# Attention row tiles of ten queries by twelve heads, with one fp32 product that turns and mixes the heads

**Profile.** One profiled execution on the slowest core, in us unless ns is written; L12 is line 12 of the kernel. 1 busy time (PEld: TensorE's weight loads), 2 busy tenths in 40 slices (PEclk: granted clock), 3 DMA queues, 4 the chain that ended last, 5 costly groups with the idle time before them and its releaser, 6 DMA issues.

```text
span 3056.9 us, 68475 instructions
## 1 busy us (share of the span) xinstructions
PE 2693.7 (88%) x19873; PEld 2544.6 (83%) x19874; DVE 2054.4 (67%) x6572; ACT 1771.1 (58%) x4780; POOL 1724.4 (56%) x1851
## 2 busy tenths in 40 slices
PE   0122999999999999999999999996599999999998
PEld 0111999999999999999999999996488888888887
DVE  6773788888888888888888888887433333333332
ACT  0122777777777777777777777775333333333333
POOL 1377466666666666666666666653244444444444
PEclk9999999999999999999999999998799999999999
DMA  3321000000000000000000000004422222222222
GB/s 105 75 66 39 4 22 16 16 19 16 16 20 16 18 20 14 22 16 13 22 16 15 20 16 16 19 11 138 126 37 38 36 36 36 36 36 36 36 37 31
DMA packets 129961, 101.34 MB, mean 33 GB/s; under 512 B 53677, under 2 KB 118858, under 8 KB 129594
## 3 DMA queue, kind: packets, MB, share of 16 engines
q0 software_dynamic: 42032, 41.71, 8.3%
q1 hardware_dynamic: 87690, 56.62, 6.8%
HBM read 58.94 MB, written 39.05 MB: 32 GB/s over the span
## 4 chain that ended last, share of the span: by engine, by line
PE 82%; POOL 4%; DVE 4%; issue 4%; SPq 3%; DMA 2%; ACT 0%; POOLq 0%; DVEq 0%; ACTq 0%
PE bank L1027 22%; PE bank L1142 16%; PE bank L1004 15%; PE bank L1158 9%; PE bank L1013 7%; PE bank L1151 3%; SPq L411 3%; POOL xs L569 3%; PE bank L974 2%; PE bank L1037 2%; PE bank L983 1%; PE bank L991 1%; PE bank L1132 1%; PE bank L1053 1%; POOL who L662 1%
## 5 line engine op out<-in xcount | busy, mean ns | idle before, releaser
L1027 PE MATMUL bank<-p_hi,vs 88*128 88x262 f32 x3456 | 669.2, 302 | 28.4 <-DVE oT L1340 23.4
L1004 PE MATMUL bank<-kT,qh 128*128 128x262 f32 x4000 | 642.2, 291 | 14.0 <-ACT prob L816 8.3
L1004 PEld LDWEIGHTS bank<-kT,qh 128*128 128x128 f32 x4000 | 541.4, 188 | 15.1 <-issue 14.3
L823 ACT ACTIVATE p_hi<-bank 88x384 fp32r<-88x384 f32 (+1 forms) x800 | 382.0, 477 | 280.1 <-PE bank L1013 269.3
L1027 PEld LDWEIGHTS bank<-p_hi,vs 88*128 88x128 f32 x3456 | 489.6, 189 | 54.5 <-issue 46.1
L1142 PE MATMUL bank<-wgu,x_hi 128*128 x1242 | 464.8, 428 | 1.6 <-DVE x_lo L1532 1.4
L914 ACT ACTIVATE sg<-bank 128x256 f32<-128x256 f32 x414 | 159.2, 385 | 522.3 <-PE bank L1142 522.3
L816 ACT ACTIVATE prob<-bank,nmax 128x262 f32<-128x262 f32 (+1 forms) x800 | 378.9, 474 | 134.4 <-DVE nmax L1316 133.8
L1316 DVE TENSOR_REDUCE nmax<-bank 128x1 f32<-128x262 f32 (+1 forms) x800 | 338.8, 424 | 159.9 <-PE bank L1004 138.6
L1538 DVE TENSOR_TENSOR hh<-sg,bank 128x256 f32<-128x256 f32 x414 | 174.4, 421 | 402.9 <-ACT sg L914 402.9
L1327 DVE TENSOR_TENSOR p_lo<-bank,p_hi 88x384 fp32r<-88x384 f32 (+1 forms) x800 | 431.0, 539 | 2.7 <-ACT p_hi L823 2.6
(11 more groups left out here) (192 smaller groups left out, 4498.2 us busy)
## 6 DMA issues: line engine op xcount, KB each, us to landing
xe<-x SPq DMA_DIRECT2D x32, 281.2 KB
wgu<-WgT SPq DMA_DIRECT2D x8, 768.0 KB, 13.1
wgu<-WuT SPq DMA_DIRECT2D x8, 768.0 KB, 14.4
wd<-WdT SPq DMA_DIRECT2D x1, 4608.0 KB, 30.6
x_in<-xs SPq DMA_DIRECT2D x32, 133.4 KB
x_res<-xs SPq DMA_DIRECT2D x32, 132.0 KB
out<-hres SPq DMA_DIRECT2D x32, 132.0 KB
n_rows<-n SPq DMA_DIRECT2D x32, 132.0 KB
```

The lines of the kernel that those rows point to most:

```text
L823: nc.scalar.activation(p_hi[:, :, 128 * r:128 * r + n], bank[2 + at][0:TILE, 0:384].rearrange("p (t q) -> p t q", t=3)[:, :, 0:n], ACT.Cop ...
L1004: ins = pe.matmul(bank[side(odd, r)][0:n, 0:KEEP], qh[:, q, 128 * r:128 * r + n], kT[:, (4 * odd + k) * KEEP:(4 * odd + k + 1) * KEEP], st ...
L1027: ins = pe.matmul(bank[4 + j][:, 0:KEEP], vs[:, t, part], p[:, t, at], start=(n == 0 and t == 0), stop=(n == len(products) - 1 and t == 2))
```

**Old kernel.**

| | before |
|---|---|
| median of 3 runs | 3057.88 us |
| the profiled execution | 3058.79 us, span 3056.9 us |
| PE busy | 2693.7 us (88%) |
| DVE busy | 2054.4 us (67%) |
| ACT busy | 1771.1 us (58%) |
| POOL busy | 1724.4 us (56%) |

**Computes.**

```python
qkv = (x @ w_qkv + b_qkv).reshape(Bq, Nq, 3, H, D).transpose(2, 0, 3, 1, 4)
q, k, v = (qkv[0] * SCALE, qkv[1], qkv[2])
attn = jnp.einsum('bhnd,bhmd->bhnm', q, k)
attn = jnp.einsum('bhnm,hg->bgnm', attn, w_l) + b_l[None, :, None, None]
attn = jax.nn.softmax(attn, axis=-1)
attn = jnp.einsum('bhnm,hg->bgnm', attn, w_w) + b_w[None, :, None, None]
out = jnp.einsum('bhnm,bhmd->bnhd', attn, v).reshape(Bq, Nq, Cq)
return out @ w_proj + b_proj
```

**Change tried.** A score row tile now holds ten queries of all twelve heads (120 rows), so a batch has 27 tiles, the last with two queries. Instead of scaling a tile, turning it and splitting it, TensorE makes three fp32 products of the unscaled tile with a 121 x 120 matrix `wz`: the head weights `w_w` times the reciprocal sums of the rows, with `b_w` against a row of ones. So the turned tile comes out with its heads already mixed; ScalarE copies it to `pT` in fp32. The values are then one fp32 product per head, key tile and half of the queries, of 16 channels padded to 32, four heads in the four column groups of the array. `oT` has three quads of heads in place of two channel parts, so the projection takes nine products in place of six. The small weights arrive as two packed arrays in place of many small loads.

```diff
+QT = 10
+ROWS = H * QT
+RT = -(-KEEP // QT)
+SPLIT = (RT + 1) // 2
+HALVES = ((0, SPLIT, 0, SPLIT * QT), (SPLIT, RT - SPLIT, SPLIT * QT, KEEP - SPLIT * QT))
+QUAD = 4
+QUADS = H // QUAD
+COLS = 32
...
+        AV = (18, 4)
...
-            def row_scale(b, r):
-                nc.scalar.activation(prob[0:n, r % P_RING, 0:KEEP], prob[0:n, r % P_RING, 0:KEEP], ACT.Copy,
-                                     scale=rz[0:n, r:r + 1]).then_inc(prob_ready, 1)
-            def p_hi_out(b, r, at):
...
+            def p_out(b, r, at):
+                n, half = queries_of(r), half_of(r)
                 act.wait_ge(t_psum, b * RT + r + 1)
+                if r == HALVES[half][0]:
+                    wait(act, u_psum, QUADS * (2 * (b - 1) + half + 1))
+                nc.scalar.activation(pT[:, :, :, QT * r:QT * r + n],
+                                     bank[2 + at][0:TILE, 0:3 * H * n].rearrange("p (t h q) -> p t h q", t=3, h=H),
+                                     ACT.Copy).then_inc(p_ready, 1)
...
+            def mix_turn(b, r, at):
+                n = queries_of(r)
+                pe.wait_ge(wz_ready, b * RT + r + 1)
+                wait(pe, p_ready, b * RT + r - 1)
+                moving = wz[0:ROWS + 1, (b * RT + r) % Z_RING, :].rearrange("p (h q) -> p h q", h=H)[:, :, 0:n]
                 for t in range(3):
-                    ins = pe.transpose(bank[2 + at][0:TILE, 128 * t:128 * t + n], prob[0:n, r % P_RING, TILE * t:TILE * t + TILE], ident[0:n, 0:n])
+                    ins = pe.matmul(bank[2 + at][0:TILE, H * n * t:H * n * (t + 1)].rearrange("p (h q) -> p h q", h=H),
+                                    prob[0:ROWS + 1, (b * RT + r) % P_RING, TILE * t:TILE * t + TILE], moving, start=True, stop=True)
                 ins.then_inc(t_psum, 1)
...
+            def av(b, p, s, odd):
+                first, count, at, n = HALVES[p]
+                pe.wait_ge(v_ready, b + 1)
+                pe.wait_ge(p_ready, b * RT + first + count)
+                if s == 0:
+                    wait(pe, oT_ready, 2 * (b - 1) + p + 1)
+                for t in range(3):
+                    for i in range(QUAD):
+                        h = QUAD * s + i
+                        ins = pe.matmul(bank[4 + p][COLS * i:COLS * i + COLS, n * s:n * s + n], vp[:, odd, t, h, :], pT[:, t, h, at:at + n],
+                                        start=(t == 0), stop=(t == 2), tile_position=(0, COLS * i))
                 ins.then_inc(u_psum, 1)
...
-                    for k in range(2):
-                        ins = pe.matmul(dst, oT[:, k, TILE * t:TILE * t + n], wp[:, k, :], start=(k == 0), stop=(k == 1))
+                    for k in range(QUADS):
+                        ins = pe.matmul(dst, oT[:, k, TILE * t:TILE * t + n], wp[:, k, :], start=(k == 0), stop=(k == QUADS - 1))
...
-            def p_lo_out(b, r, at):
-            def accumulate(b, h, j):
...
+            def mix_scaled(b, r):
+                dve.wait_ge(rz_ready, b * RT + r + 1)
+                wait(dve, t_psum, b * RT + r - Z_RING + 1)
+                dve.tensor_scalar(wz[:, (b * RT + r) % Z_RING, :], mix, rz[:, r:r + 1], None, ALU.mult).then_inc(wz_ready, 1)
+
+            def oT_out(b, p):
+                first, count, at, n = HALVES[p]
+                dve.wait_ge(u_psum, QUADS * (2 * b + p + 1))
+                wait(dve, proj_psum, b)
+                dve.tensor_copy(oT[:, :, at:at + n], bank[4 + p][:, 0:QUADS * n].rearrange("p (k q) -> p k q", k=QUADS)).then_inc(oT_ready, 1)
```

More of the change, by code:

```diff
@@ L33 @@
 CH = C // 2
-ROWS = H * KEEP
-RT = -(-ROWS // 128)
+QT = 10
+ROWS = H * QT
+RT = -(-KEEP // QT)
+LAST = KEEP - QT * (RT - 1)
+QP = RT * QT
 P_RING = 5
+Z_RING = 4
 CA = 128
@@ L41, with queries_of, half_of, tiles_of @@
 DUP = CA + 2 * CB
[L44 to L69, removed]
-BL_ROWS = (CB, CB + 32)
+LAG_T = 3
+SPLIT = (RT + 1) // 2
+HALVES = ((0, SPLIT, 0, SPLIT * QT), (SPLIT, RT - SPLIT, SPLIT * QT, KEEP - SPLIT * QT))
+def queries_of(r):
+    return LAST if r == RT - 1 else QT
+def half_of(r):
+    return int(r >= SPLIT)
+QUAD = 4
+QUADS = H // QUAD
+COLS = 32
+GT = 7
+NG = -(-RT // GT)
+GW = GT * ROWS
+BL_ROWS = (CB, CB + 32)
+def tiles_of(g):
+    return min(GT, RT - GT * g)
+EARLY = {"w_raw": 2 * 3 * C, "bv": C}
+LATE = {"bqk": 4, "wl": 2 * H, "blr": H, "mix": ROWS, "wp": QUADS * C, "bp": C, "rw": 2 * E}
+def columns(table, name):
+    names = list(table)
+    at = sum(table[n] for n in names[:names.index(name)])
+    return slice(at, at + table[name])
 T = B * KEEP
@@ L156, in build @@
         att = ExitStack()
-        p_hi = alloc(att, "p_hi", [TILE, 3, ROWS], F32R)
-        p_lo = alloc(att, "p_lo", [TILE, 3, ROWS], F32R)
-        qh = alloc(att, "qh", [128, 4, ROWS], F32R)
+        pT = alloc(att, "pT", [TILE, 3, H, KEEP])
+        qh = alloc(att, "qh", [128, 4, RT * ROWS], F32R)
         kT = alloc(att, "kT", [128, 2 * 4 * KEEP], F32R)
         q_full = alloc(att, "q_full", [128, 2, 2, GW])
-        w_raw = alloc(att, "w_raw", [128, 2, 3 * C])
         wq = alloc(att, "wq", [128, 4, 2 * DUP + C], F32R)
-        vs = alloc(att, "vs", [TILE, 3, 2 * CA + 4 * CB], F32R)
+        early = alloc(att, "early", [128, sum(EARLY.values())])
+        w_raw = early[:, columns(EARLY, "w_raw")].rearrange("p (j c) -> p j c", j=2)
+        bv = early[0:TILE, columns(EARLY, "bv")]
+        vp = alloc(att, "vp", [TILE, 2, 3, H, COLS])
         prob = alloc(att, "prob", [128, P_RING, 3 * TILE])
+        wz = alloc(att, "wz", [128, Z_RING, ROWS])
         hnT = alloc(att, "hnT", [128, 3, KEEP], F32R)
@@ L169, in build @@
         x_in = alloc(att, "x_in", [TILE, 3, XW])
-        v = alloc(att, "v", [TILE, 3, C])
-        qs = alloc(att, "qs", [128, 2, KEEP])
+        qs = alloc(att, "qs", [128, 2, QP])
         nobody = alloc(att, "nobody", [128, 128, 2], U32)
         blank = alloc(att, "blank", [128, DUP])
[L174 to L186, removed]
+        late = alloc(att, "late", [128, sum(LATE.values())], side="right")
+        bqk = late[:, columns(LATE, "bqk")]
+        wl = late[:, columns(LATE, "wl")].rearrange("p (j h) -> p j h", j=2)
+        blr = late[:, columns(LATE, "blr")]
+        mix = late[:, columns(LATE, "mix")]
+        wp = late[:, columns(LATE, "wp")].rearrange("p (k c) -> p k c", k=QUADS)
+        bp = late[0:TILE, columns(LATE, "bp")]
+        rw = late[0:CH, columns(LATE, "rw")].rearrange("p (j e) -> p j e", j=2)
         half = alloc(att, "half", [TILE, 3], side="right")
         idc = alloc(att, "idc", [TILE, 3], side="right")
-        vb = alloc(att, "vb", [128, 2], side="right")
         nmax = alloc(att, "nmax", [128, RT], side="right")
@@ L199, in build @@
         rz = alloc(att, "rz", [128, RT], side="right")
-        oT = alloc(att, "oT", [128, 2, KEEP], side="right")
+        oT = alloc(att, "oT", [128, QUADS, KEEP], side="right")
         x_res = alloc(att, "x_res", [TILE, 3, C], side="right")
@@ L384, in side @@
             return (odd + r - lag) % 2
-        HALF_SLOTS = {(0, 0): 11, (0, 1): 12, (1, 0): 15, (1, 1): 16, (2, 0): 19, (2, 1): 20, (3, 0): 2, (3, 1): 3}
-        assert all(HALF_SLOTS[g, j] > last_tile(GH * g + GH - 1) for g in range(NG - 1) for j in range(2))
+        HALF_SLOTS = {(0, 0): 11, (0, 1): 12, (1, 0): 15, (1, 1): 16, (2, 0): 24, (2, 1): 25, (3, 0): 0, (3, 1): 7}
+        assert all(HALF_SLOTS[g, j] >= GT * (g + 1) for g in range(NG - 1) for j in range(2))
         def halves(b, r, behind, nxt, this, prev):
@@ L394, in halves, with value_steps, values_over @@
                     if at + behind == r and (nxt if g < NG - 1 else this and prev)]
-        def lagging_heads(b, r, lag, prev, this):
-            return [(bb, h, j) for j in range(2) for bb, q in lagging(b, r, lag + j, prev, this)
-                    for h in range(H) if last_tile(h) == q]
+        def value_steps(b, r, prev, this):
+            steps = [(bb, p, r - AV[p]) for bb, p, have in ((b, 0, this), (b - 1, 1, prev)) if have]
+            return [(bb, p, s) for bb, p, s in steps if 0 <= s < QUADS]
+        def values_over(b, r, prev, this):
+            return [(bb, p) for bb, p, have in ((b, 0, this), (b - 1, 1, prev)) if have and r == AV[p] + QUADS]
         @block.sync
@@ L411, in _ @@
                     sp.dma_start(xe4[:, b, :, 0:C], xv[:, b]).then_inc(x_loaded[g], 16)
[L412 to L430, removed]
+            sp.dma_start(early[:], early_w).then_inc(w_loaded, 16)
+            sp.dma_start(late[:], late_w).then_inc(w_loaded, 16)
             sp.wait_ge(blank_ready, 1)
@@ L780, in q_out @@
                 for j in range(2):
-                    ins = nc.scalar.activation(qs[:, j, :], bank[6 + j][:, 0:KEEP], ACT.Identity, bias=bqk[:, j:j + 1], scale=SCALE)
+                    ins = nc.scalar.activation(qs[:, j, 0:KEEP], bank[6 + j][:, 0:KEEP], ACT.Identity, bias=bqk[:, j:j + 1], scale=SCALE)
                 ins.then_inc(qs_ready, 1)
@@ L808, in q_hi @@
                 act.wait_ge(q_full_ready, 2 * k + j + 1)
```

(129 more changed lines are left out.)

83 lines of the change are left out of this document (22 added, 61 removed).

**After the run.** New time over old: 0.9622, so faster.

The changed kernel takes 2941.35 us (2941.06 to 2942.68) against 3057.36 us: ratio 0.9622, 95% interval 0.9605 to 0.9638, or 116 us less. The forecast was 2985 us, in 2890 to 3140.

The account below looks back on a forecast made before the run. The prediction took TensorE to bound the attention: with values side by side, its terms were summed to about 54 us a batch from 56.5, about 75 us less over 32 batches, giving 2985 us, range 2890 to 3140.

Parts of the forecast that it names:

- TensorE sets the pace of the attention before: Attention of the kernel before: TensorE sets the pace, at 56.5 us a batch, 10.6 batches in 600 us.
- The values take 18 to 19 us one behind another, about 5 side by side: Value products, per batch: 72 fp32 products, 144 records of about 0.13 us, replace 180 products (22 us); order of running unknown.
- "Only neighbours overlap or none do": Value products: two records of one fp32 product hold its column group; values take 9 to 19 us; slower overall 0.37.
- The mixing makes 0.7 us a tile, +13 us a batch; the scores +1.3: TensorE, per batch: six mixing records a tile, 19 us, replace 6.0 us of transposes; score groups go from 25 to 27.
- ScalarE keeps about 42 us a batch; TensorE waits 3 to 4 us: Attention after: ScalarE's work is unevenly spread, so TensorE, at about 50 us of work a batch, waits for it.
- The removed work of ScalarE and VectorE is off the path: Attention: ScalarE loses row scaling (129.6 us in 600), VectorE the low halves and accumulation; this was called off the path.
- The sum: Attention, per batch: 56.5 + 1.3 + 13 + 1.1 - 1.5 - 1 - 17 + 3.5, given as about 54 us.

**Why the prediction was right, and where its steps missed.**

The main cause of the measured gain, 3057.36 to 2941.35 us, is that the value products of four heads run side by side in four column groups of the array. Per batch the values took 23.8 us of TensorE before and take 4.8 after. With the four heads sent through one column group, where their outputs add up, and everything else equal, a step of four heads takes 2.62 to 2.98 us in place of 0.76 to 0.86 and the kernel 3301.86 us, 7.8% slower than before the change. So the gain needs this overlap; without it the mixing product and the new form of the values cost more than they save.

In the runs told here the kernel before took 3062.2 or 3064.18 us, beside which the changed kernel stands at about 2946 or 2948 us by its ratio of 0.9622.

Step by step:

- *TensorE sets the pace of the attention before.* Right. With ScalarE's row scaling left out of the kernel before, it took 3061.79 us against 3064.18: nothing gained while TensorE was 98% busy.
- *The values take 18 to 19 us one behind another, about 5 side by side.* Right for side by side, at 4.8 us as made; one behind another they took 16.8 us, a little under the forecast. Which of the two would happen, the rows of before could not show: that the forecast took the better case was a guess, and it came true.
- *"Only neighbours overlap or none do" was the way to the other side, at 3110 to 3370 us.* It did not come as made, but it was near: with the three products of one head issued in a row, a step took 1.45 us, the batch 56.48 and the kernel 3063.89 us, all of the gain gone. As made, four groups gain a factor of 3.4 to 3.5 over one group. "TensorE: Matmul & The Clock Gate" of the Trainium skill gives, in its section on packing small matmuls, 2.38 times for three column tiles, and says that matmuls start and end strictly in program order. The runs here have four groups and no case of three, and agree that column groups work at the same time; they fit that order rule too, since reordering the same products changed the time.
- *The mixing makes 0.7 us a tile, +13 us a batch; the scores +1.3.* Near in sum. From start to start a mixing group takes 0.54 us ahead of scores and 0.71 us ahead of values, and with its waits 20.3 us a batch against 8.0 for the transposes: 12.3 more. The scores grew more than forecast, from 16.0 to 18.4 us. Scores and mixing of a tile together take 1.25 us where nothing is waited for, against 1.32 forecast.
- *ScalarE keeps about 42 us a batch; TensorE waits 3 to 4 us.* ScalarE's share was too high: 386 us of 600 make 34 us a batch of 52.65. ScalarE's records overlap: added up one by one they make 461 us of the 600, or 40.5 us a batch. The record that reads the accumulator (0.20 us) begins 0.10 us before its exponential (0.47 us) ends, and the next instruction begins 0.10 us before it ends. The wait is between two readings. TensorE's records leave 27 us of the 600 idle, 2.4 us a batch; its groups without waits add to an estimated 47.5 us (27 tiles at 1.25, the values 4.8, the projection 2.9, the next batch's projections and the routing about 6), which leaves some 5 us of the 52.65.
- *The removed work of ScalarE and VectorE is off the path.* Right for ScalarE's scaling in the kernel before; wrong for it in the kernel after. VectorE's removed work was not tried by itself. With ScalarE's row scaling put back into the changed kernel, written to a buffer that nobody reads, it took 3003.16 us: half of the gain went. Once TensorE's work had fallen, ScalarE became a limit in its crowded stretches. ScalarE's timeline in the changed kernel (start us, us, line, operation) has no gap on the tiles where it also rounds the queries of the next batch:

```profile
1226.98 0.20 ACT L805 ACTIVATION_READ_ACCUMULATOR prob<-bank,nmax 120x1 f32 x1
1227.08 0.90 ACT L800 ACTIVATE qh<-q_full 128x840 fp32r<-128x840 f32 x1
1227.87 0.47 ACT L814 ACTIVATE pT<-bank 88x360 f32<-88x360 f32 x1
1228.22 0.47 ACT L805 ACTIVATE prob<-bank,nmax 120x262 f32<-120x262 f32 x1
1228.58 0.20 ACT L805 ACTIVATION_READ_ACCUMULATOR prob<-bank,nmax 120x1 f32 x1
1228.68 0.90 ACT L800 ACTIVATE qh<-q_full 128x840 fp32r<-128x840 f32 x1
1229.47 0.47 ACT L814 ACTIVATE pT<-bank 88x360 f32<-88x360 f32 x1
1229.82 0.48 ACT L805 ACTIVATE prob<-bank,nmax 120x262 f32<-120x262 f32 x1
```

  One exponential follows the other 1.60 us apart, and so do the tiles there, though TensorE needs 1.25. ScalarE's 50% busy share of the span hides such tiles.
- *The sum.* The terms as the forecast gives them (56.5 + 1.3 + 13 + 1.1 - 1.5 - 1 - 17 + 3.5) add to 55.9 us, not to 54; the 54 is that of "about 50 us of work" and 3 to 4 of waiting. By 55.9 us the kernel would have come near 3038 us (0.6 us less in each of 32 batches), so that the forecast of 2985 us came as near as it did is in part luck. Measured is 52.65, from 56.27. The missing 3 us lie in two terms. The values brought 19.0 us, from 23.8 to 4.8, where 17 were forecast: their 22 us rest on 0.12 us for one product, and three of them take 0.36 to 0.45 us from start to start, 0.13 us for one on average. Transposes, mixing and scores, with the idle time of before and the waits of after, cost 14.7 us where 16.8 were forecast (1.3 + 13 - 1 + 3.5).

How much is left on TensorE was asked from both sides. With plain transposes in place of the mixing, TensorE had about 9 us less work per batch and the kernel was only about 39 us faster (2906.69 us, one run, at a granted clock of 0.98 in the stretch). With the scaled mixing matrix left out, and with it the division by the row sums, TensorE had the same work and the kernel was about 68 us faster (2880.59 us). So after the change TensorE's work is no longer the only limit; VectorE's scaling between exponential and mixing, or the wait for it, costs more than a mixing as cheap as plain transposes would save by itself.

**What to carry to other kernels.**

Products of few output channels belong in different column groups with neighbours in the program in different groups: here that is 3.4 to 3.5 times, and the wrong loop order alone lost all of the gain. Removing work from an engine that is not the limit may be worth nothing by itself, as ScalarE's row scaling in the kernel before, and still be what lets a cut on the limit count: put back into the changed kernel, the same scaling took half of the gain. Judge an engine that works through its tiles in program order by its densest tiles, not by its share of the span.

**What the runs showed of the hardware.**

The scaling of the mixing matrix on VectorE (128 x 120, both operands in SBUF) takes 0.28 us in most cases and up to 3.48. The tile's record in the changed kernel, 1000 to 1600 us (ns, least, median, most):

```profile
L1284 DVE TENSOR_SCALAR wz<-late,rz x306: 281/283/3479, 998.3 to 1598.3; 128x120 f32<-128x120 f32 x153
```

A long one, with what GpSimd does at that time (timelines of the two engines):

```profile
1050.94 3.48 DVE L1284 TENSOR_SCALAR wz<-late,rz 128x120 f32<-128x120 f32 x1
...
1051.09 3.23 POOL L613 TENSOR_TENSOR q_full<-qs,late 128x840 f32<-128x840 f32 x2
```

The VectorE instruction ends 0.10 us after GpSimd's two products have ended. From 1000 to 1600 us the mean over the 148 scalings with no GpSimd computation beside them is 0.32 us; over the 45 beside these products of the queries (L613) it is 1.48 us, over the others 0.34. The row maximum, which reads PSUM, keeps 0.41 to 0.43 us either way. "SBUF — State Buffer" of the Trainium skill says, in its section on who interferes with whom, that VectorE and GpSimd share a pair of SBUF ports as an exclusive lock, and that the loser waits for the whole instruction. The trace agrees that VectorE waits until GpSimd is done; here it waited for both products, though by the records its instruction began 0.15 us before them. In these 600 us the 306 scalings take 155 us, 69 us more than at 0.28 us each, or about 6 us of VectorE's time a batch. How much of the 68 us that the kernel gained without the scaling belongs to these collisions was not measured.
